# Sending all four column blocks of a chunk group through the DRAM scratch and the transposing DMA

**Trace summary.** One profiled execution on the slowest core, in us unless ns is written; L12 is line 12 of the kernel. 1 busy time (PEld: TensorE's weight loads), 2 busy tenths in 40 slices (PEclk: granted clock), 3 DMA queues, 4 the chain that ended last, 5 costly groups with the idle time before them and its releaser, 6 DMA issues.

```text
span 848.0 us, 14842 instructions
## 1 busy us (share of the span) xinstructions
PE 824.2 (97%) x3881; PEld 396.9 (47%) x3945; DVE 784.4 (93%) x1256; ACT 767.8 (91%) x1363; POOL 714.4 (84%) x780
## 2 busy tenths in 40 slices
PE   4899999999999999999999999999999999999998
PEld 3444444444444444444444444444444444444444
DVE  7989999999999999999999999999999999999963
ACT  7799999999999999999999999999999999999862
POOL 2578998888889889888888988988988888888875
PEclk9999999999999999999999999999999999999999
DMA  9256555555455555555555555555555555553321
GB/s 320 64 120 163 154 154 151 147 145 150 145 149 144 148 144 147 151 145 144 149 148 142 153 143 149 143 146 145 148 152 145 142 149 148 146 139 106 101 64 62
DMA packets 194115, 120.94 MB, mean 143 GB/s; under 512 B 143260, under 2 KB 159400, under 8 KB 194088
## 3 DMA queue, kind: packets, MB, share of 16 engines
q1 hardware_dynamic: 194088, 120.65, 50.8%
HBM read 37.75 MB, written 49.81 MB: 103 GB/s over the span
## 4 chain that ended last, share of the span: by engine, by line
PE 91%; DVE 3%; ACT 2%; DMA 1%; issue 1%; POOL 1%; SPq 1%; ACTq 0%; DVEq 0%
PE R_ps L413 13%; PE R_ps L415 13%; PE R_ps L414 13%; PE VO_ps L414 13%; PE VO_ps L413 13%; PE VO_ps L415 13%; PE F_ps L427 12%; PE XT L348 3%; DMA gate<-in_L_attn_Wo_dram 1%; DMA xT<-split_rows 1%; DVE rinv L701 0%; DVE state L719 0%; ACT halves L549 0%; DVE wr_lo L690 0%; ACT xn L527 0%
## 5 line engine op out<-in xcount | busy, mean ns | idle before, releaser
L939 POOL TENSOR_TENSOR gate<-gate 128x512 f32<-128x512 f32 x127 | 161.6, 1272 | 71.1 <-ACT gate L561 65.6
L413 PE MATMUL R_ps<-wr_hi,r_hi 128*128 128x512 f16 x512 | 194.1, 379 | 0.7 <-ACT gate L565 0.5
L414 PE MATMUL R_ps<-wr_lo,r_hi 128*128 128x512 f16 x512 | 194.0, 379 | 0.0
L415 PE MATMUL R_ps<-wr_hi,r_lo 128*128 128x512 f16 x512 | 194.0, 379 | 0.0
L414 PE MATMUL VO_ps<-wvo_lo,v_hi 128*128 128x512 f16 x512 | 193.6, 378 | 0.0
L415 PE MATMUL VO_ps<-wvo_hi,v_lo 128*128 128x512 f16 x512 | 193.6, 378 | 0.0
L413 PE MATMUL VO_ps<-wvo_hi,v_hi 128*128 128x512 f16 x512 | 193.6, 378 | 0.0
L943 POOL TENSOR_TENSOR gate<-gate 128x512 f32<-128x512 f32 x127 | 162.2, 1277 | 18.2
L948 POOL TENSOR_TENSOR x_sb<-x_sb,gate 128x512 f32<-128x512 f32 x127 | 162.1, 1277 | 0.3
L912 POOL TENSOR_TENSOR r_lo<-r,r_hi 128x512 f16<-128x512 f32 x128 | 149.4, 1167 | 9.3 <-ACT r_hi L511 9.3
L427 PE MATMUL F_ps<-wq,qT 128*128 128x512 bf16 x444 | 116.6, 379 | 3.4
(11 more groups left out here) (126 smaller groups left out, 1292.3 us busy)
## 6 DMA issues: line engine op xcount, KB each, us to landing
x_sb<-in_L_attn_x_dram SPq DMA_DIRECT2D x128, 256.0 KB, 2.7
out_dram<-x_sb SPq DMA_DIRECT2D x127, 256.0 KB, 2.3
split_rows<-halves SPq DMA_DIRECT2D x124, 128.0 KB, 1.7
yT<-y SPq DMA_TRANSPOSE x128, 2.4
xT<-split_rows SPq DMA_TRANSPOSE x124, 2.7
gate<-in_L_attn_Wo_dram SPq DMA_DIRECT2D x1, 1024.0 KB, 6.5
wv_in<-in_L_attn_Wv_dram SPq DMA_DIRECT2D x1, 1024.0 KB, 9.1
gate<-in_L_attn_Wr_dram SPq DMA_DIRECT2D x1, 1024.0 KB, 11.3
```

What stands on the lines that cost most here:

```text
L413: pe.matmul(bank[:, out], hi[:, g, c, cols], w_hi[:, c, out], start=(c == 0), stop=False)
L414: pe.matmul(bank[:, out], hi[:, g, c, cols], w_lo[:, c, out], start=False, stop=False)
L415: last = pe.matmul(bank[:, out], lo[:, g, c, cols], w_hi[:, c, out], start=False, stop=(c == HC - 1))
L939: pool.tensor_tensor(sf[:, r % 2, :], sf[:, r % 2, :], f1[:, r % 2, :], ALU.mult).then_inc(silu_done, 1)
```

**Old kernel.**

| What | Before |
|---|---|
| time, median of 3 runs (lowest to highest) | 850.37 us (849.68 to 851.92) |
| time of the profiled execution | 849.81 us |
| span of the profiled execution | 848.0 us |
| TensorE (PE) busy | 824.2 us, 97% |
| VectorE (DVE) busy | 784.4 us, 93% |
| ScalarE (ACT) busy | 767.8 us, 91% |
| GpSimd (POOL) busy | 714.4 us, 84% |
| DMA queue q1, share of 16 engines | 50.8% |
| DMA into xT, issue to landing | 2.7 us, 124 times |
| DMA into split_rows | 128.0 KB, 1.7 us, 124 times |

**Reference program.**

```python
xn = layernorm(x)                                  # x: [8, 2048, 512] f32
d = exp(-exp(time_decay))
# scan over the 2048 steps of a sequence
prev[t + 1] = xn[t] + prev[t] * d                  # prev[0] = 0
v = (xn * mix_v + prev * (1 - mix_v)) @ Wv.T
r = sigmoid((xn * mix_r + prev * (1 - mix_r)) @ Wr.T)
s = r * (v @ Wo.T)
q_x = round(xn / (rowmax|xn| / 127)); q_w = round(rhs / (colmax|rhs| / 127))
g = silu((q_x @ q_w) * row_scale * col_scale)
out = x + s * g
```

**Change tried.** All four chunks of a group, from chunk 7 on, come through the scratch and the transposing DMA, and TensorE transposes only the chunks before. ScalarE copies the halves of chunks 1 and 3, as before, and GpSimd those of chunks 0 and 2, each 128x512 int16 in each slot. The store and the transposing DMA of a tile are twice as large. The statistics of the rows and `normalise` run one tile sooner (12 and 10 tiles ahead instead of 11 and 9). To make room, three weight buffers of the start are laid into `state` and `xT`.

```diff
-    split_rows = nc.dram_tensor("split_rows", [2 * GT, 2 * P, 2 * P], I16, kind="Internal").ap()
+    split_rows = nc.dram_tensor("split_rows", [2 * GT, 2 * P, 4 * P], I16, kind="Internal").ap()
...
-        halves = sb("halves", [P, GT, 2, 2, P], I16)
-        xT = sb("xT", [P, 2, 2, GTOK])
+        halves = sb("halves", [P, 2 * GT, 2, 4, P], I16)
+        xT = sb("xT", [P, 2, 4, GTOK])
...
-        wv_in = sb("wv_in", [P, HC, H])
-        rhs_in = sb("rhs_in", [P, HC, H])
-        woT = sb("woT", [P, HC, H])
+        wv_in = state[:, :, 2 * GTOK + 1:3 * GTOK + 1]
+        rhs_in = xT[:, 0, :, :]
+        woT = state[:, :, 3 * GTOK + 1:S + 1]
...
+        block_place = {c: k for k, c in enumerate((1, 3, 0, 2))}
+
         def by_dma(u, r, ahead):
-            return (r + ahead) % 2 == 1 and not (isinstance(u, int) and u + ahead < GT + 2)
+            return not (isinstance(u, int) and u + ahead < 2 * GT - 1)
...
+        def split_tiles(u, r):
+            if isinstance(u, int) and u < 1:
+                return [of(t, 10) for t in (range(GT, 2 * GT) if u == -1 else range(2 * GT, 10 + 1))]
+            return [(u, r)] if live(u, 10) else []
...
             def store_halves(t):
-                sp.wait_ge(split_done, t - GT + 1)
+                sp.wait_ge(odd_split, t - GT + 1)
+                sp.wait_ge(even_split, t - GT + 1)
...
             def turn_halves(t):
                 g = t // GT
                 sp.wait_ge(split_stored[t % GT], 16 * g)
-                if g > 2:
+                if g == 2:
+                    sp.wait_ge(wq_ready, 1)
+                elif g > 2:
                     sp.wait_ge(scan_done, (g - 1) * GT)
...
-                act.copy(halves[:, t, :, :, :], bits[:, 1, :, :, :]).then_inc(split_done, 1)
+                act.copy(halves[:, t, :, 0:2, :], bits[:, 1, :, :, :]).then_inc(odd_split, 1)
...
+            def split_even(u, r):
+                t = (r + 10) % (2 * GT)
+                bits = xn[:, t, 0:H].bitcast(I16).rearrange("p (k o f h) -> p o h k f", o=2, f=P, h=2)
+                pool.tensor_copy(halves[:, t, :, 2:4, :], bits[:, 0, :, :, :]).then_inc(even_split, 1)
...
                 if live(u, 5):
                     lower_r(u, r)
+                for v, q in split_tiles(u, r):
+                    split_even(v, q)
                 if live(u, 0) and not ending(u):
                     wait(pool, prod_done, u + 1)
                     pool.tensor_tensor(x_sb[:, r % RING, :], x_sb[:, r % RING, :], sf[:, r % 2, :], ALU.add).then_inc(out_done, 1)
-                if live(u, 11) and (r + 11) % 2 == 1:
+                if live(u, 12) and (r + 12) % 2 == 1:
                     row_factors(u, r)
```

More of the change, by code:

```diff
@@ L176, in mixer_kernel @@
         xT_done, tmix_done, scan_done = sem("xT_done"), sem("tmix_done"), sem("scan_done")
-        split_done = sem("split_done")
+        odd_split, even_split = sem("odd_split"), sem("even_split")
         split_stored = [sem(f"split_stored{j}") for j in range(GT)]
@@ L191, in each_slot @@
         def each_slot(eng, slot):
-            for u in (-1, 0):
+            for u in (-1, 0, 1):
                 slot(u, u)
             with eng.Fori(0, B - 1) as b:
-                for r in range(1, SEQ + 1):
+                for r in range(2, SEQ + 2):
                     slot(b * SEQ + r, r)
-            for u in range((B - 1) * SEQ + 1, NT):
+            for u in range((B - 1) * SEQ + 2, NT):
                 slot(u, u)
@@ L229, in pairs @@
             return (u + ahead) // 2 if isinstance(u, int) else (u - r) // 2 + (r + ahead) // 2
+        block_place = {c: k for k, c in enumerate((1, 3, 0, 2))}
         def by_dma(u, r, ahead):
-            return (r + ahead) % 2 == 1 and not (isinstance(u, int) and u + ahead < GT + 2)
+            return not (isinstance(u, int) and u + ahead < 2 * GT - 1)
         def turned(u, r):
             if by_dma(u, r, 5):
-                return xT[:, ((r + 5) // GT) % 2, (r + 5) % GT // 2, :]
+                return xT[:, ((r + 5) // GT) % 2, block_place[(r + 5) % GT], :]
             return XT_ps[(r + 5) % 2][:, :]
+        def split_tiles(u, r):
+            if isinstance(u, int) and u < 1:
+                return [of(t, 10) for t in (range(GT, 2 * GT) if u == -1 else range(2 * GT, 10 + 1))]
+            return [(u, r)] if live(u, 10) else []
         def wait(eng, semaphore, value):
@@ L264, in store_halves @@
                 sp.dma_start(split_rows[t % (2 * GT), :, :].rearrange("(p h) f -> p h f", h=2),
-                             halves[:, t % GT, :, :, :].rearrange("p h k f -> p h (k f)")).then_inc(split_stored[t % GT], 16)
+                             halves[:, t % (2 * GT), :, :, :].rearrange("p h k f -> p h (k f)")).then_inc(split_stored[t % GT], 16)
             def turn_halves(t):
@@ L295, in slot @@
             def slot(u, r):
-                for t in range(GT, GT + 3) if u == 0 else range(GT + 3, GT + 6) if u == 1 else range(u + 8, u + 9):
-                    if u >= 0 and t < NT:
-                        turn_halves(t)
+                for v, _ in split_tiles(u - 1, r - 1) if u > -1 else []:
+                    turn_halves(v + 10)
                 if live(u, 15):
@@ L304, in slot @@
                     sp.dma_start(x_sb[:, ring, :], x_rows[bass.ds((u + 15) * P, P), :]).then_inc(x_loaded[ring], 16)
-                for t in range(GT, GT + 3) if u == -1 else range(GT + 3, GT + 6) if u == 0 else range(u + 9, u + 10):
-                    if t < NT:
-                        store_halves(t)
+                for v, _ in split_tiles(u, r):
+                    store_halves(v + 10)
                 if live(u, 4):
@@ L492, in mix_x_r @@
                 if by_dma(u, r, 5):
-                    turns = groups(u, r, 5)
                     odd = ((r + 5) // GT) % 2
-                    wait(act, xT_turned[odd], (turns - odd) * 32 + 64 * odd)
-                elif isinstance(u, int) and u < 2:
+                    wait(act, xT_turned[odd], (groups(u, r, 5) - odd) * 32 + 64 * odd)
+                else:
                     wait(act, xT_done, u + 6)
-                else:
-                    wait(act, xT_done, pairs(u, r, 5) + 4)
                 wait(act, r32_done, u + 5)
@@ L524, in normalise @@
             def normalise(u, r):
-                j, g, ring = (r + 9) % GT, ((r + 9) // GT) % 2, (r + 9) % RING
-                wait(act, rstd_done, pairs(u, r, 9) + 1)
+                j, g, ring = (r + 10) % GT, ((r + 10) // GT) % 2, (r + 10) % RING
+                wait(act, rstd_done, pairs(u, r, 10) + 1)
                 act.activation(xn[:, g * GT + j, 0:H], x_sb[:, ring, :], ACT.Identity, bias=nmr[:, g, j:j + 1],
@@ L541, in row_scales, with split_odd @@
                                    scale=1.0 / INT8_MAX).then_inc(lscale_done, 1)
[L543 to L548, removed]
-                act.copy(halves[:, t, :, :, :], bits[:, 1, :, :, :]).then_inc(split_done, 1)
[L551 to L556, removed]
+            def split_odd(u, r):
+                wait(act, xn_done, u + 11)
+                wait(act, split_stored[(r + 10) % GT], groups(u, r, 10) * 16 - 16)
+                t = (r + 10) % (2 * GT)
+                bits = xn[:, t, 0:H].bitcast(I16).rearrange("p (k o f h) -> p o h k f", o=2, f=P, h=2)
+                act.copy(halves[:, t, :, 0:2, :], bits[:, 1, :, :, :]).then_inc(odd_split, 1)
             def sigmoid_f(u, r):
@@ L576, in slot @@
                     integers(u, r)
-                if live(u, 9):
+                if live(u, 10):
                     normalise(u, r)
@@ L583, in slot @@
                     upper_v(u, r)
-                split_slot(u, r)
+                for v, q in split_tiles(u, r):
+                    split_odd(v, q)
                 if live(u, 6):
@@ L591, in fill @@
                 tables()
[L592 to L595, removed]
+                normalise(*of(0, 10))
+                normalise(*of(1, 10))
+                normalise(*of(2, 10))
+                normalise(*of(3, 10))
                 row_scales(*of(1, 6))
@@ L610, in fill @@
                 upper_wr(0)
-                normalise(*of(4, 9))
+                normalise(*of(4, 10))
                 upper_wr(1)
@@ L618, in fill @@
                 upper_wvo(0)
-                normalise(*of(5, 9))
+                normalise(*of(5, 10))
                 upper_r(*of(1, 5))
@@ L624, in fill @@
                 upper_wr(3)
-                normalise(*of(6, 9))
+                normalise(*of(6, 10))
                 act.wait_ge(inverse_spread, 1)
@@ L633, in fill @@
                 upper_v(*of(2, 5))
-                normalise(*of(7, 9))
+                normalise(*of(7, 10))
                 upper_r(*of(3, 5))
@@ L640, in fill @@
                 scale_rows(*of(2, 4))
+                normalise(*of(8, 10))
             fill()
@@ L743, in row_sums @@
             def row_sums(u, r):
-                ring, p = (r + 11) % RING, (r + 11) % 2
```

(65 more changed lines are left out.)

**After the run.** Slower: a run takes 1.7% more time than it did.

The changed kernel takes 864.71 us (median of 4 runs, 862.91 to 866.39) against 850.02 us (849.44 to 851.92) of the kernel before, run beside it: a ratio of 1.0166, 95% interval 1.0142 to 1.0189. It is slower by 14.7 us.

A forecast was written before the change was run, and what follows sets the result against it. The prediction took GpSimd, not TensorE, to set the pace after the change. Its terms, 850 + 19 (steady state) + 1 (start), summed to 870 us; it forecast 868 us, with a range of 849 to 892 us.

The forecast's parts named there:

- TensorE's saving is lost on GpSimd: Steady state: removing transposes saves TensorE 0.45 us a pair, to about 12.07, but GpSimd then needs 12.83 and sets the pace.
- The price of the copy: GpSimd, each slot: one added 128x512 int16 copy, estimated at 0.5 to 0.7 us and reckoned as 0.57 us.
- The steady term, +19 us: Steady state: GpSimd's 11.69 us plus two copies make 12.83 us a pair, 0.31 more than now, 19 us over 62 pairs.
- The start, +1 us: Start: seven tiles, not six, stored and turned at twice the size ahead of the first group by DMA add 1 us.
- predicted sum of +20 us: Whole kernel: 19 us from the steady state plus 1 us from the start, on 850 us, giving 870 us.

**Why the prediction came out, and which of its steps did not.**

The main cause of the measured outcome, +14.7 us: GpSimd sets the pace of the changed kernel. Its new copy of 128x512 int16 takes 0.57 us in each slot, and it then works 12.59 us a pair of slots (two tiles) without a gap, more than the 12.52 us that TensorE took before. With the copies left out from tile 12 on, all else unchanged, the kernel took 833.95 us instead of 864.71, a pair 12.08 us, and TensorE was the chain again. The excess in pace is small, 6.6 us over the whole kernel. The rest comes from the start, where the change loses 12.5 us, of which 4.4 come back at the end. Two places of that loss were tried and explain a part of it; the remainder is open.

- **That TensorE's saving is lost on GpSimd: right.** The prediction took 0.45 us a pair for the transposes, about 12.07 us for TensorE alone, and expected GpSimd with its new copies to need more than the pair takes now. The kernel without the copies showed 12.08. With the transposes put back on TensorE the changed kernel took 866.17 us at the same pace (12.62 us a pair against 12.63), so that their removal was worth nothing.
- **The price of the copy: right, with luck.** The prediction estimated 0.5 to 0.7 us from short one-input operations and reckoned with 0.57 us; measured is 0.57 us from start to start. Its figures (0.11 us for a fill of 4 columns, 0.75 ns for each further one) give 0.49 us for 512 columns, and the copy took 0.98 ns a column, so that the hundredth is met by chance. The Trainium skill, GPSIMD Engine Reference, section "Elementwise — side-by-side cycle accounting", gives 1.03 cycles an element for the simplest loops and at best about 1.8 for longer ones, with 769 ns for 512 elements at 1.2 GHz as its example. The trace lies between, by an estimate: a record of 0.612 us, less the 0.11 us which a fill of four columns took, is 0.98 ns an element, 1.2 cycles at that clock.
- **The steady term, +19 us: wrong, mis-sized.** The prediction had 11.69 us of GpSimd's own work a pair and 12.83 us with two copies. Measured is 12.59, thus 11.45 without them. It had counted as work all time in which no idle time was noted. GpSimd's timeline before, and ScalarE's sigmoid for which the second line waits:

```profile
409.05 0.20 POOL L933 TENSOR_TENSOR nmr<-mrs,minus_one 128x2 f32<-128x2 f32 x1
409.38 1.27 POOL L939 TENSOR_TENSOR gate<-gate 128x512 f32<-128x512 f32 x1
```

```profile
408.68 0.63 ACT L561 ACTIVATE gate<-gate 128x512 f32<-128x512 f32 x1
```

Of the step from 409.05 to 409.38 only 0.15 us is work, as the same step takes after the change (417.96 to 418.11); the other 0.18 us were a wait for the sigmoid, whose record ends at 409.31, too short to be listed as idle. The noted idle time of 0.83 us was also short by the 0.05 us by which the record ahead of it runs over its successor's start. Over tiles 24 to 112 the pace went from 12.523 to 12.629 us a pair: 4.65 us, or 6.6 for 62 pairs, not 19.
- **The start, +1 us: wrong, far too small.** The prediction put the cost of storing and turning seven tiles at twice the size, ahead of the first group, at 1 us. By tile 3 the change was 9.1 us late. Some 1.2 us of it are a later landing of the weight matrix Wo, which varied from 6.5 to 8.9 us among the runs. Of the rest two places have been tried. ScalarE waited 3.6 us (1.9 before) for the row factors of tile 8, with which it normalises that tile, ahead of the first slot's mixing; with this normalisation behind the mixing the kernel took 862.03 us. And it waited 4.9 us before chunk 8 (the first column block of tiles 8 to 11), which now comes by DMA and needs all four tiles one slot sooner than chunk 9, the first to come by DMA before; with chunk 8 on TensorE again the kernel took 862.13 us, and 2.4 of the 3.6 us that it had gained by tile 3 went into a new wait at the next group. (Waits of 2.4 and 2.7 us at that place also came in two other runs that left chunk 8 to the DMA, so that this one isn't surely the price of the edit.) Each is 2.6 to 2.7 us by the medians, with intervals that overlap the change's own, so a share of each is all that can be said, and the rest of the start's loss stays open. The prediction gave the cost to the size of the transfers and took the issue of a DMA transpose to double with it. Both fell: the issue went from 1.22 to 1.29 us (medians), and with the first seven tiles' transfers at half size the kernel took 865.73 us.
- **What the sum left out.** Before, GpSimd had slack: from tile 2 to 12 it ran at (130.98 - 70.96) / 5 = 12.00 us a pair, faster than TensorE's 12.52, and so caught up with TensorE what it had fallen behind in the start. After, it had none: from tile 4 to 12 it took (144.18 - 93.56) / 4 = 12.66 us a pair, and the difference grew from 9.1 us at tile 3 to 13.2 at tile 12. At the end 4.4 us came back, where the copies stop and TensorE has no transposes any more.

So the predicted sum of +20 us (its forecast was 868 us, +18) lay near the measured +14.7 because errors cancelled, which is luck. With 6.6 us for the pace and 4.4 given back at the end, the start cost 14.7 - 6.6 + 4.4 = 12.5 us, 11.5 more than the prediction had; its steady term was 12.4 too large, and the 4.4 of the end it didn't have. The direction rests on a step that the runs bear out; the size doesn't.

**What to carry to other kernels.**

Before work moves to an engine that looks less busy, take the time that it has left in one period of the steady state, from its timeline: 84% busy here left 12.52 - 11.45 = 1.07 us a pair, and two copies took 1.14. Count as slack also the short gaps that no idle note marks, by comparing steps from start to start with the same step where the engine is surely not waiting. And an engine that had slack could catch up after a late start; once it sets the pace itself, it can't, as the growth from 9.1 to 13.2 us between tiles 3 and 12 shows. So look in the start for the first use of what now comes by another way, and for what stands ahead of it in the in-order queues.

**What the runs showed of the hardware.**

The issue of a DMA transpose on the queue hardly depended on its size here: 1.22 us (median) for 256x256 int16 before and 1.29 us for 256x512 after, while the time to landing went from 2.7 to 3.3 us (medians). Halving the size in the start thus left the queue almost as late.

The wait of ScalarE before chunk 8 in the start (4.9 us for a DMA transpose) held up TensorE too and was followed by a lower clock there. The timeline of TensorE after:

```profile
78.87 0.81 PE L436 MATMUL F_ps<-wq,qT 128*128 128x512 bf16 x3
83.98 0.61 PE L422 MATMUL R_ps<-wr_hi,r_hi 128*128 128x512 f16 x1 [4.30 <-ACT gate L563]
84.38 0.63 PE L423 MATMUL R_ps<-wr_lo,r_hi 128*128 128x512 f16 x1
...
88.65 0.54 PE L424 MATMUL R_ps<-wr_hi,r_lo 128*128 128x512 f16 x1
89.02 0.38 PE L422 MATMUL VO_ps<-wvo_hi,v_hi 128*128 128x512 f16 x1
89.24 0.38 PE L423 MATMUL VO_ps<-wvo_lo,v_hi 128*128 128x512 f16 x1
```

After 4.3 us without work the matmuls start every 0.43 us instead of every 0.22, the lower of the two levels (1.2 instead of 2.4 GHz), until 89.02; the twelve matmuls of this product take 89.02 - 83.98 = 5.04 us, where twelve at full speed take 2.6 (73.47 to 76.07). The granted clock between 80 and 100 us is 0.83, and was 1.00 before. The Trainium skill, TensorE: Matmul & The Clock Gate, section "Part 1: The HAM clock gate", says that the clock has these two levels and none between. The trace agrees in having only matmuls of 0.61 to 0.63 us in this product before the one at 88.65, and 0.38 us ones behind it; that the level changed during that one, of 0.54 us, is my reading. These 2.4 us did not hold up GpSimd, which has the pace there: behind its own wait, which ended at 82.20 us, its timeline notes no idle time until 107.65, and there only 0.23 us.
